# Expert pick expansion on TensorE: one product over 128 partitions for two tokens, against one product over 64 partitions for each token

## Chip, cores and metric

The kernel runs on one core of one Trainium2 chip. The metric is the device time of one execution in microseconds (us); the kernel before takes 1248.16 us (median of three runs). The engines are named as in the profile: PE is TensorE's products, PEld its loads of stationary operands, DVE is VectorE, ACT is ScalarE, POOL is GpSimd, SP is SyncE.

## What is computed

For each of 16 batches of 256 tokens with 256 features: a cross-attention layer with a causal mask and a residual, then a feed-forward layer of 4096 small experts (product keys). Cut to the second part, where the change lies:

```python
xn = _rmsnorm(_layernorm(x), norm_w)                 # x after attention
q = (xn @ w_q.T).reshape(b, t, 8, 2, 128)
s1, i1 = top_k(q[..., 0, :] . keys[:, :, 0, :], 8)   # 64 keys a side, 8 heads
s2, i2 = top_k(q[..., 1, :] . keys[:, :, 1, :], 8)
fs, pk = top_k(s1[..., :, None] + s2[..., None, :], 8)
fi = expert index (i1 * 64 + i2) at pk               # 64 picks a token
hidden = gelu(xn . expert_down[fi]) * relu(fs)
out = x + sum over the picks of hidden * expert_up[fi]
```

The kernel doesn't gather experts. It computes all 4096 products of a token with `expert_down`, and multiplies each by a weight that is the sum of the pick scores of that expert (zero for an expert that wasn't picked). The tensor of these weights, `s_all`, is what the changed code makes.

## The kernel before

Everything stays in the core's memory after a setup of some 130 us. The batches then run through a pipeline written out by hand: a pass `it` is 16 slots `k`, and in a slot each engine's program holds, in a fixed order, its part of four batches at once. Stage "front" is the attention and the key search of batch `it`, "pick" finds and expands the picks of batch `it - 1`, "dense" and "tail" run the expert products of batch `it - 2` and finish batch `it - 3`. Engines meet by semaphores only; each engine works through its own list in order. A full pass is about 68 us, and there are 19 passes; the stage "pick" is in passes 1 to 16, "dense" starts in pass 2 (a full one is `it` 2 to 15; 16 lacks "front").

In a slot with all stages TensorE runs 24 products of 256 columns and one of 512 for the dense stage (lines L1006, L988, L990, L1012), some of the front (L1057 to L1119), and in slots 8 to 15 (`S_AT`) the expansion of one group of `GT` = 16 token positions (L1038).

The expansion. A batch has 256 tokens, as two halves `t` = 0, 1 of 128. `picks` holds, for a token, 64 picks: a code of the partition, a code of the column `j` and a weight in two float16 parts (high and low). At slot 5 (`TURN_AT`) four transposes (L1024) put them the other way: partition `t * 64 + pick`, column = position in the half. ScalarE copies them into `codes_t` (L463) and `weights_t` (L468). So one position `c` stands for two tokens: the rows 0 to 63 are the picks of token `c` of half 0, the rows 64 to 127 those of token `c` of half 1.

For each group `g` VectorE's `one_hot` (slots 7 to 14, `HOT_AT`) writes three tiles: `hot_a` (L796: 16 positions x 128, one where the partition code matches), `hot_j` (L800: 16 x 32, one where the column code matches) and `hot_b` (L805: `hot_j` times the weights). As both tokens share the contraction over 128 rows, `hot_b` has for each position and weight part 64 columns, 32 for each token `z`, and `weights_t` carries zeros for the rows of the other token. `hot_a` and `hot_b` have two buffers each.

TensorE then does 32 products for a group (16 positions, 2 weight parts): stationary `hot_a` (128 x 128), moving `hot_b` (128 x 64). Positions 0 to 7 go to one PSUM bank (`s_ps[0]`), 8 to 15 to the other. ScalarE copies both banks into `s_all` (L481, two instructions of 128 x 512). Group `g` on TensorE waits for `hot_ready` (VectorE) and for `s_stored` (ScalarE's copy of the group before); `hot_a` of group `g` waits for `s_filled` of group `g - 2`, as tile buffers come free.

Of the kernel before, what the change touches and what calls it, by code (L numbers as in the profile page):

```python
# [6 lines left out]
def cross_attention_and_expert_ffn(  # L7
# [27 lines left out]
    F32, F16 = mybir.dt.float32, mybir.dt.float16  # L35
    U16, I32 = mybir.dt.uint16, mybir.dt.int32
    ALU = mybir.AluOpType
    ACT = mybir.ActivationFunctionType
    X = mybir.AxisListType.X

    P = 128
    NBATCH, NTOK, D = x.shape
    NT = NTOK // P
# [3 lines left out]
    NPICK = NHEAD * K  # L47
# [3 lines left out]
    NSIM = 2 * NHEAD * NKEY  # L51
    BANK = 512
    GT = 16
    HG = GT // 2
    NG = P // GT
    SLOTS = NPAIR
    TURN_AT = 5
# [23 lines left out]
    with es:  # L81

        def sb(name, shape, dt=F32):
            return es.enter_context(nc.sbuf_tensor(name, shape, dt))
# [48 lines left out]
        wexp = sb("wexp", [P, NT])  # L133
        winv = sb("winv", [P, NT])
        codes_t = sb("codes_t", [P, 2, P, 2], F16)
        weights_t = sb("weights_t", [P, P, 2, NT, 2], F16)
        token_scale = sb("token_scale", [P, 3, NT])
        hot_a = sb("hot_a", [P, 2, GT, P], F16)

        hot_b = sb("hot_b", [P, 2, GT, 2, NT * NE], F16)  # L140
        hot_j = sb("hot_j", [P, GT, NE], F16)

        work = hot_a[:, 0].rearrange("p c t -> p (c t)")
# [219 lines left out]
        def _(pool):  # L363
# [3 lines left out]
            st.add(nc.gpsimd.memset(minus16[:], 0.0))  # L367
            st.add(nc.gpsimd.memset(causal[:], 0.0))
            st.add(nc.gpsimd.memset(ident_bf[:], 0.0))
            st.add(nc.gpsimd.memset(weights_t[:].rearrange("p c q t e -> p (c q t e)"), 0.0))  # L370
            st.add(nc.gpsimd.iota(col[:], [[1, P]], base=0, channel_multiplier=0,
                                  allow_small_or_imprecise_dtypes=True))
            st.add(nc.gpsimd.iota(ranks[:], [[1, K], [0, 2]], base=0, channel_multiplier=0,
# [35 lines left out]
        def _(act):  # L409
# [22 lines left out]
            def body(it, stages):  # L432
                for k in range(SLOTS):
# [16 lines left out]
                    if "pick" in stages:  # L450
                        b = it - 1
                        if k == 0:
                            act.wait_ge(sims_used, (b + 1) * NT)
                            after(act, picks_ready, b)
                            nc.scalar.activation(
                                top_at16[:],
                                top_at[:].rearrange("p s t h k -> p k (s t h)").unsqueeze(3).to_broadcast(
                                    [P, K, 2 * NT * NHEAD, 2]), ACT.Copy).then_inc(top_at16_ready, 1)
                        if k == TURN_AT:
                            act.wait_ge(picks_turned, b + 1)  # L460
                            after(act, hot_ready, b * NG)
                            turned = s_ps[0][:].bitcast(F16)
                            nc.scalar.activation(  # L463
                                codes_t[:].rearrange("p q t e -> p (q t) e"),
                                turned[:, 0 : 2 * P].unsqueeze(2).to_broadcast([P, 2 * P, 2]), ACT.Copy)
                            for t in range(NT):
                                rows = slice(t * NPICK, (t + 1) * NPICK)
                                w = nc.scalar.activation(  # L468
                                    weights_t[rows, :, :, t, :],
                                    turned[rows, 2 * P : 4 * P].rearrange("p (q t) -> p t q", q=2).unsqueeze(  # L470
                                        3).to_broadcast([NPICK, P, 2, 2]), ACT.Copy)
                            w.then_inc(picks_t_ready, 1)
                        if k in S_AT:
                            g = S_AT.index(k)
                            if g == 0:
                                after(act, w_ready, (b - 1) * NPAIR)
                            act.wait_ge(s_filled, b * NG + g + 1)
                            tiles = s_all[:, (it + 1) % 2].rearrange("p j (t n) -> p t j n", t=NT)
                            for half in range(2):
                                at = g * GT + half * HG  # L480
                                s = nc.scalar.activation(  # L481
                                    tiles[:, :, :, at : at + HG],
                                    s_ps[half][:].rearrange("p (n t j) -> p t j n", t=NT, n=HG), ACT.Copy,
                                    scale=s_scale[:, 0:1])
                            s.then_inc(s_stored, 1)
                    if "front" in stages:
# [74 lines left out]
        def _(dve):  # L561
# [226 lines left out]
            def one_hot(g, b, hot):  # L788

                if g == 0:  # L790
# [10 lines left out]
                    hot_j[:].rearrange("p t (c e) -> p t c e", e=2), every(1, NE),  # L801
                    pairs(col[:, 0:NE]).unsqueeze(1).to_broadcast([P, GT, NE // 2, 2]), ALU.is_equal))
                hot.met()
                runs = [P, GT, 2 * NT, NE]
                nc.vector.tensor_tensor(  # L805
                    hot_b[:, g % 2].rearrange("p t q (z c) -> p t (q z) c", z=NT),
                    hot_j[:].unsqueeze(2).to_broadcast(runs),
                    weights_t[:, cols].rearrange("p t q z e -> p t (q z) e").unsqueeze(3).to_broadcast(
                        [P, GT, 2 * NT, NE // 2, 2]), ALU.mult).then_inc(hot_ready, 1)

            def times_weight(it, k):

# [107 lines left out]
        def _(pe):  # L920
# [73 lines left out]
            def body(it, stages):  # L994
                for k in range(SLOTS):
# [21 lines left out]
                    if "pick" in stages:  # L1017
# [9 lines left out]
                        if k in S_AT:  # L1027
# [4 lines left out]
                            else:  # L1032
                                pe.wait_ge(s_stored, b * NG + g)
                            for i in range(GT):

                                o = s_ps[i // HG][:, i % HG * NT * NE : (i % HG + 1) * NT * NE]
                                for part in range(2):
                                    m = mm(o, hot_a[:, g % 2, i, :], hot_b[:, g % 2, i, part, :],  # L1038
                                           start=(part == 0), stop=(part == 1))
                            m.then_inc(s_filled, 1)  # L1040
                    if "front" in stages:
                        front(it, k)
# [103 lines left out]
```

## Time and profile before

| | us |
|---|---|
| median of three runs | 1248.16 (1247.35 to 1249.68) |
| the profiled execution's own time | 1250.31 |
| its span, first to last instruction | 1248.5 |
| PE / PEld busy | 1114.5 / 923.8 |
| DVE busy | 1055.5 |
| ACT busy | 839.6 |
| POOL busy | 57.5 |

The profiled execution is 2.15 us above the median of the runs, and its time is 1.8 us above its span. Busy times are sums over the whole span; PE's ends are modelled, and its products overlap in the pipeline, so one product's duration is much longer than the distance to the next one's start.

### The profile page before, as it was taken

The numbers are of one execution on the slowest core, as the hardware profiler recorded it, in microseconds if no ns is written. First come the engines' busy times: TensorE is split into PE (matmuls) and PEld (weight loads), VectorE is DVE, ScalarE is ACT, GpSimd is POOL, SyncE is SP. The second block draws the span as 40 slices with busy tenths as digits, with TensorE's granted clock in tenths as the row PEclk, the third lists the DMA queues.
The fourth block names the chain that finished last, engine by engine and source line by source line (L and its number), as shares of the span: only waits on it lengthen the run. The fifth ranks groups of instructions, "written<-read, shape, count | busy, mean of one in ns | idle before, by whom it ended". The sixth has DMA issues, their size and how long they took to land.

```text
span 1248.5 us, 30557 instructions
## 1 busy us (share of the span) xinstructions
PE 1114.5 (89%) x11848; PEld 923.8 (74%) x11848; DVE 1055.5 (85%) x3863; ACT 839.6 (67%) x1664; POOL 57.5 (5%) x33
## 2 busy tenths in 40 slices
PE   7006449999999999999999999999999999998998
PEld 5004337888888888888888888888888888887887
DVE  1099898989989898989898998989898989899732
ACT  2007257777777777777777777777777777776775
POOL 1424240000000000000000000000000000000000
PEclk9557679999999999999999999999999999999999
DMA  9900000000000000000000000000000000000000
GB/s 232 184 0 1 17 1 18 2 27 2 27 2 1 27 2 27 2 27 2 27 2 27 2 27 2 2 27 2 27 2 27 2 27 2 11 1 11 2 10 9
DMA packets 25808, 26.46 MB, mean 21 GB/s; under 512 B 1216, under 2 KB 25664, under 8 KB 25664
## 3 DMA queue, kind: packets, MB, share of 16 engines
q1 hardware_dynamic: 25664, 24.52, 8.1%
q8 instruction: 93, 1.52, 0.5%
q14 instruction: 51, 0.42, 0.1%
HBM read 20.32 MB, written 4.19 MB: 20 GB/s over the span
## 4 chain that ended last, share of the span: by engine, by line
PE 64%; DVE 18%; ACT 8%; issue 5%; SPq 4%; DMA 1%; ACTq 0%; DVEq 0%
PE bank L1006 21%; PE bank L988 12%; PE bank L1038 9%; PE bank L990 6%; PE bank L1119 6%; PE bank L1012 3%; DVE hot_a L796 3%; SPq L315 3%; DVE hot_b L805 2%; PE bank L1076 2%; PE bank L1103 2%; ACT bank L439 2%; ACT L504 1%; PE bank L1083 1%; PE bank L1057 1%
## 5 line engine op out<-in xcount | busy, mean ns | idle before, releaser
L1006 PE MATMUL bank<-z,down_t 128*128 128x256 f16 x3072 | 379.5, 274 | 8.5 <-ACT w_lo L429 8.5
L988 PE MATMUL bank<-up,w_hi 128*128 128x256 f16 x2048 | 349.7, 273 | 1.9 <-DVEq L839 1.9
L1006 PEld LDWEIGHTS bank<-z,down_t 128*128 128x128 f16 x3072 | 292.6, 98 | 65.9 <-ACT w_lo L429 20.4
L439 ACT ACTIVATE bank<-bank,gelu_scale 128x256 f32<-128x256 f32 x512 | 207.7, 444 | 175.6 <-PE bank L1006 173.2
L990 PE MATMUL bank<-up,w_lo 128*128 128x256 f16 x1024 | 279.5, 273 | 0.0
L819 DVE TENSOR_TENSOR bank<-bank,s_all 128x512 f32<-128x512 f32 x256 | 177.5, 693 | 88.5 <-ACT bank L439 83.2
L988 PEld LDWEIGHTS bank<-up,w_hi 128*128 128x128 f16 x2048 | 199.6, 98 | 49.8 <-issue 2.1
L481 ACT ACTIVATE s_all<-bank,s_scale 128x512 f32<-128x512 f32 x256 | 161.9, 684 | 81.8 <-PE bank L1038 80.8
L422 ACT ACTIVATE w_hi<-bank 128x512 f16<-128x512 f32 x256 | 154.9, 605 | 32.1 <-DVE bank L819 31.6
L1038 PE MATMUL bank<-hot_b,hot_a 128*128 128x64 f16 x4096 | 143.7, 195 | 29.4 <-DVE hot_b L805 25.4
L1038 PEld LDWEIGHTS bank<-hot_b,hot_a 128*128 128x128 f16 x4096 | 138.4, 99 | 39.0 <-DVE hot_b L805 33.5
L805 DVE TENSOR_TENSOR hot_b<-hot_j,weights_t 128x2048 f16<-128x2048 f16 x128 | 158.6, 1239 | 4.4
L796 DVE TENSOR_TENSOR hot_a<-codes_t,col 128x2048 f16<-128x2048 f16 x128 | 157.2, 1228 | 2.2 <-PE bank L1038 2.1
L429 ACT ACTIVATE w_lo<-bank 128x512 f16<-128x512 f32 x256 | 153.0, 598 | 1.0 <-PE bank L1012 1.0
L990 PEld LDWEIGHTS bank<-up,w_lo 128*128 128x128 f16 x1024 | 100.2, 98 | 11.8
L1119 PE MATMUL bank<-keys_q,z 128*128 128x512 f16 x384 | 96.1, 389 | 7.4 <-DVE z L891 7.4
L1012 PE MATMUL bank<-w_hi,minus 128*128 128x512 f16 x256 | 97.3, 380 | 4.0 <-ACT w_hi L422 3.3
L702 DVE FIND_INDEX8 top_at<-top,sims 128x8 uint16<-128x64 f32 x512 | 100.1, 219 | 0.0
L704 DVE MAX8 top<-sims 128x8 f32<-128x64 f32 x512 | 67.8, 210 | 0.7 <-ACT sims L416 0.4
L1057 PE MATMUL bank<-ident,normed 128*128 128x128 f32 x128 | 20.7, 286 | 53.4 <-DVE normed L565 53.4
L1119 PEld LDWEIGHTS bank<-keys_q,z 128*128 128x128 f16 x384 | 34.1, 100 | 40.8 <-issue 11.4
L800 DVE TENSOR_TENSOR hot_j<-codes_t,col 128x512 f16<-128x512 f16 x128 | 57.4, 449 | 0.0
(125 smaller groups left out, 1087.3 us busy)
## 6 DMA issues: line engine op xcount, KB each, us to landing
x_in<-in_x SPq DMA_DIRECT2D x16, 256.0 KB, 3.2
q_t<-in_ctx SPq DMA_DIRECT2D x16, 256.0 KB, 3.1
s_all<-in_L_ffn_expert_down SPq DMA_DIRECT2D x2, 2048.0 KB, 23.3
s_all<-in_L_ffn_expert_up SPq DMA_DIRECT2D x2, 2048.0 KB, 32.4
out_dram<-x SPq DMA_DIRECT2D x16, 256.0 KB, 2.2
up<-in_L_ffn_w_q SPq DMA_DIRECT2D x1, 2048.0 KB, 10.5
up<-in_L_ffn_keys SPq DMA_DIRECT2D x2, 256.0 KB, 5.9
up<-in_L_xattn_w_q SPq DMA_DIRECT2D x1, 256.0 KB, 2.9
```

What stands on the lines that cost most here:

```text
L422: nc.scalar.activation(w_hi[:, n % WBUF].rearrange("p e t -> p (e t)"), h_ps[n % HBUF][:], ACT.Copy).then_inc(w_hi_ready, 1)
L429: nc.scalar.activation(w_lo[:, n % WBUF].rearrange("p e t -> p (e t)"), h_ps[n % HBUF][:], ACT.Copy).then_inc(w_lo_ready, 1)
L439: g = nc.scalar.activation(tile, tile, ACT.Gelu, scale=gelu_scale[:, 2 * k + e : 2 * k + e + 1])
L481: s = nc.scalar.activation(tiles[:, :, :, at : at + HG], s_ps[half][:].rearrange("p (n t j) -> p t j n", t=NT, n=HG), ACT.Copy, scale=s_sc ...
L796: hot.add(nc.vector.tensor_tensor(hot_a[:, g % 2].rearrange("p t (c e) -> p t c e", e=2), every(0, P), pairs(col[:]).unsqueeze(1).to_broad ...
L805: nc.vector.tensor_tensor(hot_b[:, g % 2].rearrange("p t q (z c) -> p t (q z) c", z=NT), hot_j[:].unsqueeze(2).to_broadcast(runs), weights ...
L819: nc.vector.tensor_tensor(tile, tile, s_all[:, of % 2, 2 * j : 2 * j + 2, :].rearrange("p e t -> p (e t)"), ALU.mult).then_inc(w_ready, 1)
L988: mm(acc[t], w_hi[:, (n - UP_LAG) % WBUF, e, cols], up[:, 2 * j + e, part, :], start=(j == 0 and e == 0 and t == 0 and part == 0), stop=Fa ...
L990: u = mm(acc[t], w_lo[:, (n - UP_LAG) % WBUF, e, cols], up[:, 2 * j + e, 0, :], start=False, stop=last, skip_group_check=True)
L1006: h = mm(h_ps[n % HBUF][:, e * NTOK : (e + 1) * NTOK], down_t[:, gp, a, j * P : (j + 1) * P], z16[:, (it + 1) % 3, zp, a, :], start=(e == ...
L1038: m = mm(o, hot_a[:, g % 2, i, :], hot_b[:, g % 2, i, part, :], start=(part == 0), stop=(part == 1))
L1119: m = mm(f_ps[c][:, :], z16[:, b % 3, zp, a, t * P : (t + 1) * P], keys_q[:, kp, a, c * BANK : (c + 1) * BANK], start=(j == 0), stop=(j == ...
```

## The change

One product per token. The contraction of a product runs over the 64 rows of its own token, so `hot_b` needs no columns for the other token: it halves to 16 x 2 x 32, and `weights_t` halves too and needs no zeros. A group has 64 products (16 positions, 2 weight parts, 2 tokens) with 32 columns each in place of 32 with 64. Token half 0 uses rows 0 to 63 and writes bank `s_ps[0]`, half 1 uses rows 64 to 127 and writes `s_ps[1]`; the two alternate. `hot_a` and `hot_j` stay as they are.

```diff
-        weights_t = sb("weights_t", [P, P, 2, NT, 2], F16)
+        weights_t = sb("weights_t", [P, P, 2, 2], F16)
-        hot_b = sb("hot_b", [P, 2, GT, 2, NT * NE], F16)
+        hot_b = sb("hot_b", [P, 2, GT, 2, NE], F16)
...
-            st.add(nc.gpsimd.memset(weights_t[:].rearrange("p c q t e -> p (c q t e)"), 0.0))
...
-                            for t in range(NT):
-                                rows = slice(t * NPICK, (t + 1) * NPICK)
-                                w = nc.scalar.activation(
-                                    weights_t[rows, :, :, t, :],
-                                    turned[rows, 2 * P : 4 * P].rearrange("p (q t) -> p t q", q=2).unsqueeze(
-                                        3).to_broadcast([NPICK, P, 2, 2]), ACT.Copy)
+                            w = nc.scalar.activation(
+                                weights_t[:],
+                                turned[:, 2 * P : 4 * P].rearrange("p (q t) -> p t q", q=2).unsqueeze(
+                                    3).to_broadcast([P, P, 2, 2]), ACT.Copy)
...
-                            for half in range(2):
-                                at = g * GT + half * HG
+                            for t in range(NT):
                                 s = nc.scalar.activation(
-                                    tiles[:, :, :, at : at + HG],
-                                    s_ps[half][:].rearrange("p (n t j) -> p t j n", t=NT, n=HG), ACT.Copy,
+                                    tiles[:, t, :, g * GT : (g + 1) * GT],
+                                    s_ps[t][:].rearrange("p (n j) -> p j n", n=GT), ACT.Copy,
...
-                runs = [P, GT, 2 * NT, NE]
+                runs = [P, GT, 2, NE]
                 nc.vector.tensor_tensor(
-                    hot_b[:, g % 2].rearrange("p t q (z c) -> p t (q z) c", z=NT),
-                    hot_j[:].unsqueeze(2).to_broadcast(runs),
-                    weights_t[:, cols].rearrange("p t q z e -> p t (q z) e").unsqueeze(3).to_broadcast(
-                        [P, GT, 2 * NT, NE // 2, 2]), ALU.mult).then_inc(hot_ready, 1)
+                    hot_b[:, g % 2], hot_j[:].unsqueeze(2).to_broadcast(runs),
+                    weights_t[:, cols].unsqueeze(3).to_broadcast([P, GT, 2, NE // 2, 2]), ALU.mult).then_inc(hot_ready, 1)
...
                             for i in range(GT):
-
-                                o = s_ps[i // HG][:, i % HG * NT * NE : (i % HG + 1) * NT * NE]
                                 for part in range(2):
-                                    m = mm(o, hot_a[:, g % 2, i, :], hot_b[:, g % 2, i, part, :],
-                                           start=(part == 0), stop=(part == 1))
+                                    for t in range(NT):
+                                        rows = slice(t * NPICK, (t + 1) * NPICK)
+                                        m = mm(s_ps[t][:, i * NE : (i + 1) * NE], hot_a[rows, g % 2, i, :],
+                                               hot_b[rows, g % 2, i, part, :], start=(part == 0), stop=(part == 1))
```

On TensorE, in a slot of a full pass that holds a group and a quarter of the key search (`z` with `keys_q`), the list before reads:

```order
L990 MATMUL bank<-up,w_lo 128x256
L1038 MATMUL bank<-hot_b,hot_a 128x64 [waits s_stored,hot_ready]
L1038 MATMUL bank<-hot_b,hot_a 128x64 x31
L1119 MATMUL bank<-keys_q,z 128x512 [waits copied]
L1119 MATMUL bank<-keys_q,z 128x512 x5
L1006 MATMUL bank<-z,down_t 128x256 [waits w_lo_ready]
```

The same place in the changed kernel, where the line numbers are 7 lower:

```order
L983 MATMUL bank<-up,w_lo 128x256
L1031 MATMUL bank<-hot_b,hot_a 128x32 [waits s_stored,hot_ready]
L1031 MATMUL bank<-hot_b,hot_a 128x32 x63
L1112 MATMUL bank<-keys_q,z 128x512 [waits copied]
L1112 MATMUL bank<-keys_q,z 128x512 x5
L999 MATMUL bank<-z,down_t 128x256 [waits w_lo_ready]
```

Nothing is in another place; the waits are the same, and the group has twice the products at half the columns. Each product is issued with its own load of `hot_a`, before and now.

On VectorE, one group of `one_hot` and what stands around it in the slot, before:

```order
L819 TENSOR_TENSOR bank<-bank,s_all 128x512 [waits gelu_ready]
L796 TENSOR_TENSOR hot_a<-codes_t,col 128x2048 [waits s_filled]
L800 TENSOR_TENSOR hot_j<-codes_t,col 128x512 [waits hot_ready]
L805 TENSOR_TENSOR hot_b<-hot_j,weights_t 128x2048 [waits dve_hot]
L565 TENSOR_SCALAR normed<-x_in,mean_var,rstd 128x256 [waits front_filled]
```

and in the changed kernel:

```order
L812 TENSOR_TENSOR bank<-bank,s_all 128x512 [waits gelu_ready]
L791 TENSOR_TENSOR hot_a<-codes_t,col 128x2048 [waits s_filled]
L795 TENSOR_TENSOR hot_j<-codes_t,col 128x512 [waits hot_ready]
L800 TENSOR_TENSOR hot_b<-hot_j,weights_t 128x1024 [waits dve_hot]
L560 TENSOR_SCALAR normed<-x_in,mean_var,rstd 128x256 [waits front_filled]
```

The order is the same there too; only the last tile's size changes, 2048 to 1024.

## Rows read from the trace of the kernel before

**Rows 1.** Page: busy time by engine; granted clock in 40 slices.
```profile
PE 1114.5 (89%) x11848; PEld 923.8 (74%) x11848; DVE 1055.5 (85%) x3863; ACT 839.6 (67%) x1664; POOL 57.5 (5%) x33
PEclk9557679999999999999999999999999999999999
```
**Rows 2.** Windows: PE, PEld, DVE, ACT, POOL busy (count), clock, DMA share, GB/s.
```profile
150.00:190.00 40.00, 20.39 (x294) 14.95 (x294) 39.33 (x107) 17.34 (x26) 13.13 (x5) 0.72 0.00 1
240.00:1200.00 960.00, 945.98 (x10437) 791.93 (x10435) 875.07 (x3304) 712.94 (x1415) 0.00 (x0) 1.00 0.04 12
```
**Rows 3.** Timeline, PE: start, length, products; a slot, then one line 12 passes apart.
```profile
703.29 1.10 PE L1038 MATMUL bank<-hot_b,hot_a 128*128 128x64 f16 x32
704.22 1.46 PE L1119 MATMUL bank<-keys_q,z 128*128 128x512 f16 x6
705.51 1.47 PE L1006 MATMUL bank<-z,down_t 128*128 128x256 f16 x12
706.82 0.38 PE L1012 MATMUL bank<-w_hi,minus 128*128 128x512 f16 x1
...
277.64 0.39 PE L1024 MATMUL bank<-ident,hot_a 128*128 128x128 f16 x4
...
1089.35 0.39 PE L1024 MATMUL bank<-ident,hot_a 128*128 128x128 f16 x4
```
**Rows 4.** Waits, 240 to 1200: us in total, times, longest.
```profile
ACT s_all L481 <- PE bank L1038: 52.0, 90, 0.7
PE bank L1006 <- ACT w_lo L429: 7.9, 13, 0.6
PE bank L1038 <- DVE hot_b L805: 0.2, 1, 0.2
```
**Rows 5.** Groups by line and form: busy, mean ns of one; idle before, its releaser.
```profile
L1038 PE MATMUL bank<-hot_b,hot_a 128*128 128x64 f16 x4096 | 143.7, 195 | 29.4 <-DVE hot_b L805 25.4 <-ACT s_all L481 2.5
L1038 PEld LDWEIGHTS bank<-hot_b,hot_a 128*128 128x128 f16 x4096 | 138.4, 99 | 39.0 <-DVE hot_b L805 33.5 <-issue 3.1
L481 ACT ACTIVATE s_all<-bank,s_scale 128x512 f32<-128x512 f32 x256 | 161.9, 684 | 81.8 <-PE bank L1038 80.8
L805 DVE TENSOR_TENSOR hot_b<-hot_j,weights_t 128x2048 f16<-128x2048 f16 x128 | 158.6, 1239 | 4.4
L758 DVE TENSOR_TENSOR hot_a<-hot_a 128x1024 f16<-128x1024 f16 x16 | 11.1, 692 | 0.6
L468 ACT ACTIVATE weights_t<-bank 64x512 f16<-64x512 f16 x32 | 18.9, 590 | 0.2
```
**Rows 6.** Timeline, PEld and PE: float32 products of the setup; two loads after a wait.
```profile
24.30 7.25 PE L954 MATMUL bank<-up 128*128 128x64 f32 x64
14.26 1.99 PE L1076 MATMUL bank<-normed_t,wqk 128*128 128x256 f32 x8 [0.74 <-ACT normed_t L416]
...
357.08 0.11 PEld L1038 LDWEIGHTS bank<-hot_b,hot_a 128*128 128x128 f16 x2 [0.40 <-DVE hot_b L805]
```
**Rows 7.** Timeline of pass 1: PE's first and last group, VectorE's first.
```profile
154.00 1.89 PE L1038 MATMUL bank<-hot_b,hot_a 128*128 128x64 f16 x32 [12.08 <-DVE hot_b L805]
186.84 1.89 PE L1038 MATMUL bank<-hot_b,hot_a 128*128 128x64 f16 x32 [4.97 <-DVE hot_b L805]
...
151.13 1.22 DVE L796 TENSOR_TENSOR hot_a<-codes_t,col 128x2048 f16<-128x2048 f16 x1
```
**Rows 8.** Waits, 1138 to 1156, the start of pass 16.
```profile
PE bank L988 <- DVEq L839: 1.9, 1, 1.9
PE bank L1012 <- ACT w_hi L422: 1.4, 2, 1.2
```
**Rows 9.** Timeline of the start; the page's instruction queue.
```profile
1.42 0.95 POOL L370 MEMSET weights_t<- 128x1024 f16 x1
4.81 1.57 PEld L928 LDWEIGHTS bank<-ident,up 128*128 128x128 f32 x8 [4.81 <-DMA up<-in_L_xattn_w_k]
q8 instruction: 93, 1.52, 0.5%
```

More of the change, by code:

```diff
@@ L53, in cross_attention_and_expert_ffn @@
     GT = 16
-    HG = GT // 2
     NG = P // GT
```

## The prediction, as it was put on record

> **What bounds the kernel now.** I read the page first: the busy shares of all engines are high, and TensorE is granted nearly full speed from the seventh of the 40 slices on, so its products run at the upper of its two levels, 2.4 GHz [rows 1]. An average over the span doesn't say which engine a stage waits for, so I cut the span into windows [rows 2]. From 240 to 1200 us PE is busy for 945.98 of 960 us, at a granted clock of 1.00. The waits of that stretch [rows 4] say the same: the largest one that stops PE's products is 7.9 us in 13 pieces, for ScalarE; for VectorE's `hot_b` PE waits 0.2 us in all, while ScalarE waits 52.0 us for PE's groups. Passes keep a strict beat: from the transposes at 277.64 to those 12 passes later at 1089.35 it is 67.64 us a pass [rows 3]. So from pass 2 on, time added to or taken from TensorE's list goes into the result one to one, and VectorE, busy for 875.07 of those 960 us, has 9% to spare.
>
> Two places differ. In pass 1 (150 to 190 us) there is no dense work yet: VectorE is busy for 39.33 of 40 us and PE for 20.39 [rows 2], and PE's first and last groups wait 12.08 and 4.97 us for `hot_b` [rows 7]. At the start of pass 16, where TensorE no longer has attention products to do, PE waits 1.9 us and 1.4 us for work that VectorE finishes late [rows 8].
>
> **What a product costs.** A product's recorded length (195 ns on average for the groups, [rows 5]) is its way through the pipeline. What counts is the distance between starts, which the timeline gives [rows 3]: 32 products of 64 columns from 703.29 to 704.22, 29 ns each; 6 of 512 columns to 705.51, 215 ns; 12 of 256 to 706.82, 109 ns. These lie on a line: columns / 2.4 GHz plus 2.5 ns. Each of these distances includes a load of 128 x 128 weights, which was hidden behind the product before it.
>
> **The products, changed.** A group has 64 products of 32 columns in place of 32 of 64: the same 2048 columns, but 64 loads and 64 fixed parts. No row shows a product over 64 rows, or one of 32 columns, so I bound the distance from both sides.
> - Above: 29 ns as today [rows 3], if halving the columns bought nothing. A group would take 64 x 29.1 = 1.86 us against 0.93.
> - The line, for 32 columns: 13.3 + 2.5 = 15.8 ns, 1.01 us a group.
> - Below: two halves at work at once, half of what one takes alone, about 8.5 ns and 0.54 us a group.
>
> Between these I look at the load, because a product this short may not hide it. The setup has such a case [rows 6]: 64 float32 products of 64 columns take 7.25 us, 113 ns each, though their columns need at most 62 ns, by the 1.99 us that 8 float32 products of 256 columns take. The loads set that beat. For float16 the load is much shorter: two of them behind a wait last 0.11 us together [rows 6] and one lasts 99 ns on average [rows 5], so the second started some 10 to 15 ns after the first. With 15 ns for the load and most of the fixed 2.5 ns the distance is 17 ns, and a group takes 64 x 17 = 1.09 us. I take this value: it is the nearest to the line with the load counted, and it gives nothing for the two halves overlapping and charges nothing for the change of shape. That is +0.158 us a group. Of the 16 passes with groups 15 run on TensorE's beat, with 8 groups each: 120 x 0.158 = **+19.0 us**.
>
> **VectorE.** `hot_b` falls from 128 x 2048 at 1239 ns to 128 x 1024; an operation of that size and type takes 692 ns [rows 5]. At best it saves 0.62 us (half), at worst nothing, if the new shape of its operands ran slower; I take 0.54 us. In the 14 full passes and most of the last this buys nothing, as TensorE's list covers it. In pass 1 it counts: eight `hot_b` stand in VectorE's list before PE's last group starts at 186.84 [rows 7], and VectorE doesn't pause: 8 x 0.54 = **-4.3 us**. In pass 16 the two waits of 1.9 and 1.4 us [rows 8] are for work behind eight groups of `one_hot`, which end 4.3 us earlier: **-3.3 us**. Together 0 to -8.
>
> **ScalarE.** Two writes of `weights_t` on 64 partitions at 590 ns [rows 5] become one on 128; at worst that costs as much as the two, at best it saves one, 16 times. In full passes it lies beside TensorE's work, in pass 1 VectorE reaches the first `one_hot` at 151.13 [rows 7], far behind it: 0. The two copies of a group stay 128 x 512 at 684 ns [rows 5]; only the order of reading within a bank changes, and ScalarE's 712.94 of 960 us [rows 2] leave room for any small difference. `s_filled` and `s_stored` stand where they did; ScalarE and `hot_a` of the next group but one are released 0.16 us later within a slot of 5 us: 0.
>
> **Setup and code.** POOL's `memset` of 0.95 us goes, but TensorE's first load waits until 4.81 us for a DMA [rows 9]: 0. TensorE's stream grows by 4096 products and 4096 loads, a third; the queue that fetches instructions moved 1.52 MB at 0.5% of the DMA engines' time [rows 9]. In a group instructions must arrive every 8.5 ns in place of 14.5; no row shows that rate, and where it failed the distance would grow towards today's (rival 2).
>
> **The sum.** 1250.3 us (the profiled execution's own time) + 19.0 - 4.3 - 3.3 = 1261.7. That execution is 2.15 us above the median, so against it: **1259.6 us**, 0.9% slower. By the line alone (15.8 ns) it would be 1250, by 18.5 ns 1271: the forecast's own range. The sign turns at 15.5 ns.
>
> **Rivals.**
> 1. *The halves run side by side* (faster). Products on rows 0 to 63 and on rows 64 to 127 share neither rows nor bank, and neither do their loads. If a product on one half starts while the other half still loads or streams, two products take the 17 ns of one: 0.54 us a group, 120 x -0.386 = -46.3, with -7.6 from VectorE: 1194 us. At 12.8 ns, about half of that overlap, it is 1227. VectorE would stay under its limit: 61.7 us a pass by its 875.07 of 960, less 4.3, in a pass of 64.6. Against it: loads may still go in one after the other, 10 to 15 ns apart, and then it stops near my value. It decides below 15.5 ns. The Trainium skill, "TensorEngine Tiling (Array Packing)", Tiling Modes, says that tiles operate independently and load and multiply in parallel.
> 2. *The columns don't matter* (much slower). If a product, its load and its issue cost the same at 32 columns as at 64, the distance stays 29 ns: 120 x 0.93 = +111.6, less 7.6: 1352 us; at 22.5 ns, half way, it is 1301. For it: all rows lie at 64 columns or more, so the line may end there. Against it: two loads 10 to 15 ns apart. The Trainium skill, the same page, Instruction Overhead, states a fixed cost of about 60 cycles: one column takes as long as 60, and one shouldn't split a dimension that is already small. By that, as an estimate, 25 ns a product and 1321 us; the trace's distances, all at 64 columns or more, can't contradict it.
> 3. *TensorE empties at each change of shape* (slower). If a product over 64 rows can't start until those over 128 rows have left the pipeline, each group pays twice the time that a product is still under way when the next may start, 195 - 29 = 0.166 us: 240 x 0.166 = +39.8 on the forecast, 1299 us. Every row of before has 128 rows, so none speaks for or against it. The same page of the Trainium skill, Key Properties, says that a change of mode drains the engine.
>
> **Chances.** Forecast 0.32, rival 1 0.28, rival 2 0.20, rival 3 0.20. Faster by over 0.2% (2.5 us, about what a measurement of this kernel can tell): 0.26 from rival 1 and 0.04 from the forecast's lower end, 0.30. Within 0.2%: 0.10, from the same end and the edge of rival 1. Slower: 0.60. Range 1205 to 1325: below it lies the fuller overlap of rival 1 (0.10), above it the last third of rival 2's way from 17 to 29 ns (0.08).
>
> **What the profile will show.** The length of a group of 64 products in a full pass: 1.09 us by the forecast, 0.54 to 0.8 by rival 1, 1.4 to 1.86 by rival 2; by rival 3 a gap before the first product and behind the last, with a normal beat between. A beat of passes of 68.9 us in place of 67.64. `hot_b` at 0.69 us. PE still busy for over 98% of 240 to 1200 us with no wait for `hot_b`; pass 1 shorter by 4 us. I am wrong if the distance isn't 15.5 to 18.5 ns, if PE waits for another engine in full passes, or if the granted clock there falls from 1.00.

## The result and the profile after

The changed kernel takes 1245.84 us (median, 1244.51 to 1246.85) against 1248.40 us for the kernel before on the same chip, 14 executions each: a ratio of 0.9976 with a 95% interval of 0.9968 to 0.9983. A second comparison on another occasion gave 1245.36 against 1248.79, 0.9972 (0.9962 to 0.9982). The prediction was 1259.6 us. The change is a gain of 0.2 to 0.3% where a loss of 0.9% was forecast, and every term of the sum has to be looked at again.

The page and the groups of after, which answer to [rows 1], [rows 5] and [rows 9]:

```profile
PE 1119.2 (90%) x15944; PEld 904.3 (73%) x15944; DVE 992.5 (80%) x3863; ACT 827.2 (67%) x1648; POOL 54.7 (4%) x32
q8 instruction: 125, 2.05, 0.7%
...
L1031 PE MATMUL bank<-hot_b,hot_a 64*128 64x32 f16 x8192 | 123.8, 174 | 23.4 <-DVE hot_b L800 23.0 <-ACT s_all L476 0.4
L800 DVE TENSOR_TENSOR hot_b<-hot_j,weights_t 128x1024 f16<-128x1024 f16 x128 | 92.2, 720 | 4.4
```

VectorE is 63.0 us lighter. PE has 4096 products more, and its busy time rises by 4.7 us only. The windows and waits of the full passes, which answer to [rows 2] and [rows 4]:

```profile
150.00:190.00 40.00, 24.72 (x580) 16.24 (x581) 39.14 (x139) 21.96 (x34) 11.87 (x5) 0.68 0.01 2
240.00:1200.00 960.00, 949.57 (x14075) 775.34 (x14068) 815.34 (x3267) 700.78 (x1401) 0.00 (x0) 1.00 0.04 13
...
ACT s_all L476 <- PE bank L1031: 57.6, 102, 0.7
DVE hot_a L791 <- PE bank L1031: 19.6, 32, 0.9
PE bank L999 <- ACT w_lo L427: 8.0, 13, 0.6
```

TensorE is still the engine that sets the beat, at a granted clock of 1.00, and no PE wait for `hot_b` is left. VectorE now waits more for TensorE (`hot_a`, 19.6 us in place of 2.1), which costs nothing while it has 15% to spare.

The timeline of a slot in a full pass, PE, which answers to [rows 3] (start, length, products), and the transposes of one pass and of the pass 12 later:

```profile
704.15 0.27 PE L983 MATMUL bank<-up,w_lo 128*128 128x256 f16 x1
704.26 0.38 PE L981 MATMUL bank<-up,w_hi 128*128 128x256 f16 x2
704.48 0.27 PE L983 MATMUL bank<-up,w_lo 128*128 128x256 f16 x1
704.69 0.96 PE L1031 MATMUL bank<-hot_b,hot_a 64*128 64x32 f16 x64
705.58 1.47 PE L1112 MATMUL bank<-keys_q,z 128*128 128x512 f16 x6
706.89 1.47 PE L999 MATMUL bank<-z,down_t 128*128 128x256 f16 x12
...
272.28 0.39 PE L1017 MATMUL bank<-ident,hot_a 128*128 128x128 f16 x4
...
1087.26 0.39 PE L1017 MATMUL bank<-ident,hot_a 128*128 128x128 f16 x4
```

From the group's first start to the next line it is 0.89 us, and not the 1.09 of the forecast. But the group starts 0.21 us after the last product ahead of it, where a product of 256 columns is normally followed after 0.11 (704.15 to 704.26): 0.10 us are lost when the shape changes from 128 to 64 rows. The change back also delays the second product behind the group by 0.01 us: L1112 to L999 is 1.31 us, against 1.29 before. The beat of the full passes is 814.98 / 12 = 67.92 us a pass against 67.64 before.

The queue of loads shows what is lost on the way in. One load of before, then two of after:

```profile
703.18 1.08 PEld L1038 LDWEIGHTS bank<-hot_b,hot_a 128*128 128x128 f16 x32
...
704.68 0.86 PEld L1031 LDWEIGHTS bank<-hot_b,hot_a 64*128 64x128 f16 x64 [0.21 <-issue]
705.58 0.33 PEld L1112 LDWEIGHTS bank<-keys_q,z 128*128 128x128 f16 x3
```

Before, the first load of a group starts 0.11 us ahead of its product (703.18 to 703.29), beside the last product ahead of the group. After, it starts 0.01 us ahead, and the queue of loads stands idle for 0.21 us without a wait for another engine. Across the change of shape the load doesn't run ahead of its product.

Pass 1, first and last group, which answer to [rows 7]:

```profile
151.76 1.03 PE L1031 MATMUL bank<-hot_b,hot_a 64*128 64x32 f16 x64 [10.78 <-DVE hot_b L800]
181.19 1.03 PE L1031 MATMUL bank<-hot_b,hot_a 64*128 64x32 f16 x64 [4.58 <-DVE hot_b L800]
```

**Where the 5.2 us between the two profiled executions come from** (1250.31 and 1245.07 us), cut at the transposes that begin a batch's expansion (the raw starts of L1024 and L1017): setup -1.0, pass 1 -4.66 (71.32 to 66.66), the 13 full passes behind it +3.55 in all, the start of pass 16 -3.13 (66.03 to 62.90), the rest -0.1. The medians differ by 2.6 us only, and the windows around the start of pass 16 show most of the reason. First before, then after (length, PE, PEld, DVE, ACT, POOL busy, clock, DMA share, GB/s):

```profile
1144.00:1146.00 2.00, 0.84 (x7) 0.37 (x4) 1.94 (x4) 0.91 (x3) 0.00 (x0) 1.00 0.00 0
1146.00:1148.00 2.00, 0.15 (x2) 0.05 (x2) 1.82 (x6) 1.50 (x4) 0.00 (x0) 1.00 0.00 0
1148.00:1150.00 2.00, 2.00 (x13) 1.54 (x14) 1.97 (x4) 0.00 (x0) 0.00 (x0) 0.67 0.42 139
1150.00:1152.00 2.00, 2.00 (x11) 1.34 (x10) 1.90 (x9) 0.00 (x0) 0.00 (x0) 0.50 0.00 0
1152.00:1154.00 2.00, 2.00 (x18) 1.56 (x17) 1.76 (x7) 1.53 (x4) 0.00 (x0) 0.98 0.01 4
```

```profile
1142.30:1144.30 2.00, 0.42 (x3) 0.03 (x1) 1.88 (x5) 1.76 (x4) 0.00 (x0) 1.00 0.00 0
1144.30:1146.30 2.00, 1.88 (x18) 1.71 (x19) 1.90 (x3) 0.05 (x1) 0.00 (x0) 1.00 0.37 131
```

Before, PE was idle for 3.0 of 4 us and then ran at the lower of its two levels (0.50 is 1.2 GHz) for over 3 us: 2 x 0.33 + 2 x 0.50 + 2 x 0.02 = 1.7 us lost. After, it was idle for 1.7 us and the clock stayed. So of the 3.13 us the clock is 1.7 and what is gone of the waits 1.4. Experiment 8 bears this out: it has before's one-hots in that stretch, its profiled execution has no fall there, and the stretch takes 64.36 us, 1.7 less than before's 66.03. The setup (which differs by a few us among all the kernels below) and this fall of the clock aren't the change's doing for certain; without them the trace gives -4.66 + 3.55 - 1.4 = -2.5 us, which is the difference of the medians.

### The profile page after: what moved, and what is told of

Read it like the earlier page. It is cut to its first block, busy times and chain, and to the rows that moved or that the text cites. A ratio compares the mean times of both kernels' runs of the same rounds, so it can differ in the third digit from the quotient of the medians.

```text
span 1243.2 us, 38732 instructions
## 1 busy us (share of the span) xinstructions
PE 1119.2 (90%) x15944; PEld 904.3 (73%) x15944; DVE 992.5 (80%) x3863; ACT 827.2 (67%) x1648; POOL 54.7 (4%) x32
## 3 DMA queue, kind: packets, MB, share of 16 engines
q8 instruction: 125, 2.05, 0.7%
## 4 chain that ended last, share of the span: by engine, by line
PE 75%; DVE 10%; ACT 7%; SPq 4%; issue 3%; DMA 1%; DVEq 0%; ACTq 0%
PE bank L999 25%; PE bank L981 16%; PE bank L1031 8%; PE bank L983 8%; PE bank L1112 7%; PE bank L1005 4%; SPq L314 3%; PE bank L1069 2%; PE bank L1096 2%; PE bank L1050 2%; ACT L499 1%; PE bank L1076 1%; DVE hot_a L791 1%; ACT w_lo L427 1%; ACT bank L437 1%
## 5 line engine op out<-in xcount | busy, mean ns | idle before, releaser
L999 PE MATMUL bank<-z,down_t 128*128 128x256 f16 x3072 | 379.6, 274 | 8.5 <-ACT w_lo L427 8.5
L999 PEld LDWEIGHTS bank<-z,down_t 128*128 128x128 f16 x3072 | 291.6, 98 | 67.3 <-ACT w_lo L427 20.8
L791 DVE TENSOR_TENSOR hot_a<-codes_t,col 128x2048 f16<-128x2048 f16 x128 | 159.7, 1248 | 20.9 <-PE bank L1031 20.6
L1031 PEld LDWEIGHTS bank<-hot_b,hot_a 64*128 64x128 f16 x8192 | 111.1, 93 | 53.2 <-DVE hot_b L800 27.9
L1031 PE MATMUL bank<-hot_b,hot_a 64*128 64x32 f16 x8192 | 123.8, 174 | 23.4 <-DVE hot_b L800 23.0
L1112 PE MATMUL bank<-keys_q,z 128*128 128x512 f16 x384 | 98.8, 397 | 7.4 <-DVE z L884 7.4
L800 DVE TENSOR_TENSOR hot_b<-hot_j,weights_t 128x1024 f16<-128x1024 f16 x128 | 92.2, 720 | 4.4
L1112 PEld LDWEIGHTS bank<-keys_q,z 128*128 128x128 f16 x384 | 33.6, 100 | 43.7 <-issue 13.2
L414 ACT ACTIVATE sims<-bank 128x512 f32<-128x512 f32 x64 | 38.2, 598 | 23.4 <-PE bank L1112 16.1
```

The source lines that it names most:

```text
L791: hot.add(nc.vector.tensor_tensor(hot_a[:, g % 2].rearrange("p t (c e) -> p t c e", e=2), every(0, P), pairs(col[:]).unsqueeze(1).to_broad ...
L999: h = mm(h_ps[n % HBUF][:, e * NTOK : (e + 1) * NTOK], down_t[:, gp, a, j * P : (j + 1) * P], z16[:, (it + 1) % 3, zp, a, :], start=(e == ...
L1031: m = mm(s_ps[t][:, i * NE : (i + 1) * NE], hot_a[rows, g % 2, i, :], hot_b[rows, g % 2, i, part, :], start=(part == 0), stop=(part == 1))
L1112: m = mm(f_ps[c][:, :], z16[:, b % 3, zp, a, t * P : (t + 1) * P], keys_q[:, kp, a, c * BANK : (c + 1) * BANK], start=(j == 0), stop=(j == ...
```

## The experiments

All are compared with the changed kernel's 1245.84 us, or with the kernel before as it ran beside them (1248.7 to 1249.4 us).

**1. The halves in turn.**

```diff
-                            for i in range(GT):
-                                for part in range(2):
-                                    for t in range(NT):
+                            for t in range(NT):
+                                for i in range(GT):
+                                    for part in range(2):
```

> All 32 products of token 0 are issued first and then all 32 of token 1, so that consecutive products lie on the same half of the rows; everything else is the changed kernel. Theory (two halves work side by side; a product of 32 columns occupies its own half for 25 ns, and neighbours on different halves overlap): 64 x 25 ns = 1.60 us a group in place of 0.80, +0.80 us x 120 groups = +96 us, about 1340 us. Rival (12.5 ns is simply what a product of 32 columns costs, whichever half it lies on): the order does not matter, 1246 us.

Measured: 1329.74 us (1329.32 to 1330.79), ratio to before 1.0649 (1.0629 to 1.0668). A group and the next line of PE:

```profile
731.32 1.68 PE L1031 MATMUL bank<-hot_b,hot_a 64*128 64x32 f16 x64
732.93 0.66 PE L1050 MATMUL bank<-ident,normed 128*128 128x128 f32 x4
```

The same 64 products take 1.61 us in place of 0.89. In the changed kernel the single records start alternately 3 to 4 and 21 to 22 ns apart; here they are 25 ns apart, but for a few where one half hands over to the other. The halves do work side by side: a product holds its own half for some 25 ns, and its neighbour on the other half starts 4 ns after it.

**2. Products of 32 columns over whole rows.**

```diff
-                                    for t in range(NT):
-                                        rows = slice(t * NPICK, (t + 1) * NPICK)
-                                        m = mm(s_ps[t][:, i * NE : (i + 1) * NE], hot_a[rows, g % 2, i, :],
-                                               hot_b[rows, g % 2, i, part, :], start=(part == 0), stop=(part == 1))
+                                    m = mm(s_ps[part][:, i * NE : (i + 1) * NE], hot_a[:, g % 2, i, :],
+                                           hot_b[:, g % 2, i, part, :], start=True, stop=True)
```

> 32 products of 32 columns over all 128 rows in a group, alternating between the two banks, in place of 64 over 64 rows. The two tokens of a pair and the high and low parts are mixed up, so the computation of the picks is changed; the work of VectorE and ScalarE stays that of the changed kernel. Theory (one product costs 25 ns on the rows that it uses, and the rest of a group's time is the change of shape): 32 x 25 ns = 0.80 us and no change of shape, 0.17 us a group less than the changed kernel, over 104 to 120 groups -18 to -20 us, about 1227 us. Rival A (a product of 32 columns costs the 17 ns of the prediction and only the halves' way of working makes it 25): 0.54 us a group, -0.43 x 104 = -45 us, about 1201 us. Rival B (the overlap comes from the two banks and not from the two halves): 12.5 ns, 0.40 us, about 1187 us.

Measured: 1222.62 us (1220.52 to 1223.49). PE's timeline:

```profile
702.84 0.27 PE L983 MATMUL bank<-up,w_lo 128*128 128x256 f16 x1
702.95 0.95 PE L1029 MATMUL bank<-hot_b,hot_a 128*128 128x32 f16 x32
703.75 1.46 PE L1110 MATMUL bank<-keys_q,z 128*128 128x512 f16 x6
```

32 products in 0.80 us are 25 ns each, though consecutive ones go to different banks: the two banks alone give no overlap, and 32 columns don't bring the 17 ns of the forecast. The group follows the product ahead of it after the normal 0.11 us. The 23.2 us between this run and the changed kernel are what the changes of shape cost: 0.19 us for each of the 120 groups on TensorE's beat, 0.10 on the way in, 0.08 on the way back and 0.01 at the second product behind.

**3. Two more changes of shape.** The group's loop is a function `expand(b, g, positions)`, called for the first half of the positions (with its waits) ahead of `product_with_up` and for the second half behind it:

```diff
+                    if "pick" in stages and k in S_AT:
...
+                        expand(b, g, range(GT // 2))
                     if lagged(stages, k, UP_LAG) and k >= S_AT[0]:
                         product_with_up(it, k)
...
+                            m = expand(it - 1, S_AT.index(k), range(GT // 2, GT))
```

> Each group's 64 products are issued in two portions of 32, one before and one after the twelve 128-row products of the up projection, so that TensorE changes its shape four times a group and not twice; nothing else changes. Theory (a change of shape there and back costs 0.17 us): +0.17 us x 120 groups = +20 us, about 1266 us. Rival (the gap ahead of a group belongs to its waits for other engines, and the one behind it to the matmul that follows, whatever its shape): 1246 us.

Measured: 1283.38 us (1282.80 to 1284.02), 37.5 us above the changed kernel, nearly twice what was expected. PE's timeline, then its wait from 240 to 1200 us:

```profile
703.59 0.38 PE L1014 MATMUL bank<-w_hi,minus 128*128 128x512 f16 x1
703.81 0.38 PE L981 MATMUL bank<-up,w_hi 128*128 128x256 f16 x2
...
714.88 0.38 PE L1014 MATMUL bank<-w_hi,minus 128*128 128x512 f16 x1
715.20 0.57 PE L992 MATMUL bank<-hot_b,hot_a 64*128 64x32 f16 x32
715.69 0.39 PE L981 MATMUL bank<-up,w_hi 128*128 128x256 f16 x2
```

```profile
PE bank L992 <- DVE hot_b L800: 11.7, 13, 1.0
```

Behind the product of 512 columns the next one normally starts after 0.22 us; a 64-row product starts after 0.32, without a wait: again 0.10. The second portion has no wait in its list at all, and it too starts 0.21 us behind a product of 256 columns (716.90 to 717.11), so the gap doesn't belong to a wait. 32 products and the way back take 0.49 us where 64 take 0.89, so a product is 12.5 ns and the way back 0.89 - 0.80 = 0.09. Two more changes are 0.10 + 0.08 (0.09 less the 0.0125 of an ordinary start) + 0.01 behind, 0.19 x 120 = 23 us. The rest is a wait that I had not foreseen: the first portion stands earlier in PE's list, so the first group of every pass waits 0.9 us for `hot_b`, 11.7 us in the window. Together 35 of the 37.5.

**4. Half the columns.**

```diff
-                                        m = mm(s_ps[t][:, i * NE : (i + 1) * NE], hot_a[rows, g % 2, i, :],
-                                               hot_b[rows, g % 2, i, part, :], start=(part == 0), stop=(part == 1))
+                                        cols = slice(part * NE // 2, (part + 1) * NE // 2)
+                                        m = mm(s_ps[t][:, i * NE : (i + 1) * NE][:, cols], hot_a[rows, g % 2, i, :],
+                                               hot_b[rows, g % 2, i, part, cols], start=True, stop=True)
```

> Each of the 64 products of a group writes 16 columns in place of 32 (the high part the first 16 of a position, the low part the last 16, without summing them), which changes the computation of the picks; everything else is the changed kernel. Theory (25 ns is a floor of a small product on its half, not a price by columns): no change, 1246 us. Rival (a pair's 25 ns is its 32 columns and a fixed part): about 18 ns a pair, 0.58 us a group, -0.22 us x 104 = -23 us, about 1223 us.

Measured: 1244.61 us (1244.20 to 1245.86). PE's timeline:

```profile
705.27 0.96 PE L1032 MATMUL bank<-hot_b,hot_a 64*128 64x16 f16 x64
706.16 1.47 PE L1113 MATMUL bank<-keys_q,z 128*128 128x512 f16 x6
```

0.89 us again: with 16 columns a product isn't cheaper than with 32. A half is held for 25 ns either way, so 25 ns is a floor.

**5. Half the weights.** The edit is shown against experiment 2's kernel:

```diff
+                                    n = P if g == 0 else P // 2
-                                    m = mm(s_ps[part][:, i * NE : (i + 1) * NE], hot_a[:, g % 2, i, :],
+                                    m = mm(s_ps[part][0:n, i * NE : (i + 1) * NE], hot_a[:, g % 2, i, 0:n],
```

> As the run with 32 products of 32 columns over whole rows (1222.6 us), but in seven of eight groups each product loads 64 columns of weights in place of 128 and writes 64 partitions (the first group of a pass stays whole), which leaves out half of the picks' sums besides. Theory A (25 ns is the load of 128 columns of weights): the distance of products falls towards 12.5 ns, 0.40 us less in 112 groups, -45 us, or -25 us if these narrower products are a change of shape as well, 1178 to 1198 us. Theory B (25 ns is a fixed price of a load and a product, whatever their size): the distance stays 25 ns; 1223 us without a change of shape, 1243 us with one.

Measured: 1265.33 us (1264.50 to 1266.26), above both theories. PE's timeline:

```profile
704.89 0.27 PE L983 MATMUL bank<-up,w_lo 128*128 128x256 f16 x1
705.09 1.19 PE L1030 MATMUL bank<-hot_b,hot_a 128*64 128x32 f16 x32
706.21 1.48 PE L999 MATMUL bank<-z,down_t 128*128 128x256 f16 x12
```

The group starts 0.20 us after the product ahead of it, so a shape of 128 x 64 has the price of a change as well. And its 32 products take 1.12 us with the way back: their single records are 32 ns apart, not 25. Fewer columns of weights make a product dearer here, so nothing speaks for theory A. The Trainium skill, "TensorEngine Tiling (Array Packing)", Gotcha 2: Feature Incompatibilities, says that splitting the array by columns rules out the fast load of weights; the 32 ns agree with that in direction. If so, these loads are of another kind than those of 128 columns, and the run doesn't rule out that the 25 ns are the time of such a load. What sets the floor stays open.

**6. VectorE's part alone.** The tiles of the changed kernel, the 32 products of before:

```diff
+                                o = s_ps[i // 8][:, i % 8 * NT * NE : (i % 8 + 1) * NT * NE]
...
+                                    m = mm(o, hot_a[:, g % 2, i, :], hot_b[:, g % 2, i].rearrange("p q c -> p (q c)"),
+                                           start=(part == 0), stop=(part == 1))
```

> VectorE's and ScalarE's half of the change alone: the one-hots without the zeros, but 32 products of 64 columns over all 128 rows as before the change (each product mixes the two tokens of a pair and the high and low parts, so the computation of the picks is changed). Theory (the parts add up: a group takes from the last matmul ahead of it to the first behind it 1042 ns in this form against 913 ns for 32 columns over whole rows, at 1222.6 us): 1222.6 + 128 x 0.129 = 1239 us, 9 us below the kernel before. Rival (VectorE's saving is worth something only with the other half of the change): 1248 us.

Measured: 1237.09 us (1236.00 to 1241.52) against 1249.39, -12.3 us. The transposes of two passes, 12 apart:

```profile
274.82 0.39 PE L1017 MATMUL bank<-ident,hot_a 128*128 128x128 f16 x4
1082.92 0.39 PE L1017 MATMUL bank<-ident,hot_a 128*128 128x128 f16 x4
```

This profiled execution is the slowest of the four (1241.52 us, the others 1236.00 to 1237.26), with the clock at 0.50 for over 3 us at the start of pass 16 and a longer setup (140.28 us to the first transposes, 138.68 before); the beat of the full passes isn't touched by either. It is 808.10 / 12 = 67.34 us a pass, 0.30 less than before. The lighter one-hots are worth something in the full passes too, where the prediction gave them nothing. The wait that goes stood in before's trace, in the waits of 240 to 1200 us:

```profile
PEld bank L1038 <- DVE hot_b L805: 5.2, 13, 0.5
```

It is the queue of loads that waited, 0.4 us ahead of the first group of each pass; a load of that wait is the last row of [rows 6].

**7. TensorE's part alone.** Before's tiles with the zeros, and 64 products:

```diff
+                                    for t in range(NT):
+                                        rows = slice(t * NPICK, (t + 1) * NPICK)
+                                        m = mm(s_ps[t][:, i * NE : (i + 1) * NE], hot_a[rows, g % 2, i, :],
+                                               hot_b[rows, g % 2, i, part, t * NE : (t + 1) * NE], start=(part == 0), stop=(part == 1))
```

> TensorE's half of the change alone, on the kernel before: its one-hots with the zeros stay, and 64 products over 64 rows and 32 columns take the place of the 32, each half reading its own 32 of the 64 columns; the result is the reference's. Theory (a group takes 1102 ns in place of 1042, with the change of shape in it): 0.060 us x 128 = +8 us at the most, and +4 us if the longer groups hide the waits for VectorE, 1252 to 1256 us. Rival (17 ns a product and no price of a change of shape, as in the prediction): +19 us, 1267 us.

Measured: 1258.16 us (1254.04 to 1258.72) against 1249.39, +8.8 us, ratio 1.0071 (1.0058 to 1.0085), 2 us above the range expected and 9 below the rival. The other way round, the changed kernel less experiment 6 is 1245.84 - 1237.09 = +8.75 (two occasions, between which the kernel before differed by 1.0 us). The two parts add up: -12.3 + 8.8 = -3.5, with -2.6 and -3.4 measured for both. In the profiled execution (1254.04, the fastest of five) PE was idle for 2.9 us at the start of pass 16 as before, and the clock didn't fall:

```profile
1149.00:1151.00 2.00, 0.91 (x6) 0.31 (x4) 1.97 (x5) 1.10 (x3) 0.00 (x0) 1.00 0.00 0
1151.00:1153.00 2.00, 0.20 (x2) 0.22 (x3) 1.82 (x5) 1.31 (x3) 0.00 (x0) 1.00 0.00 0
1153.00:1155.00 2.00, 2.00 (x21) 1.78 (x20) 1.93 (x5) 0.00 (x0) 0.00 (x0) 1.00 0.41 139
```

So an idle stretch of that length is followed by the lower level in one execution and not in another; what the other four executions (1257.19 to 1258.72) lost besides is not in a trace.

**8. The changed form in passes 1 and 16 only.** Both forms stand in the program, chosen by batch (`b in (0, NBATCH - 1)`), with a second, light tile of weights:

```diff
+                if b in APART:
+                    nc.vector.tensor_tensor(
+                        packed(g), hot_j[:].unsqueeze(2).to_broadcast([P, GT, 2, NE]),
+                        weights_p[:, cols].unsqueeze(3).to_broadcast([P, GT, 2, NE // 2, 2]),
+                        ALU.mult).then_inc(hot_ready, 1)
```

> The changed form for the first and the last batch only (passes 1 and 16, where VectorE's one-hots are on the path), the form of before for the fourteen between; the result is the reference's. Theory (the gain of the change lies in those two passes, 4.7 and 3.1 us in the traces, and the passes between only lose): 1248.4 - 7.8 = 1240.6 us. Rival (the gain of the two passes needs the lighter one-hots in the passes next to them): no gain, 1246 to 1248 us.

Measured: 1244.29 us (1243.12 to 1244.90) against 1249.39, -5.1 us; 7.8 were expected. Pass 1 gave its part (66.78 us between transposes). The wait at the start of pass 16 is still there:

```profile
PE bank L1032 <- ACT w_hi L428: 1.4, 2, 1.2
```

It comes ahead of batch 15's groups. What makes it late are the one-hots of the pass before, and those were still the heavy ones: in experiment 6, where they are light, PE has no such wait. The other part of the expected 3.1 us, 1.7, was the fall of the clock in before's profile.

**9. A candidate: the light form for the first group of every pass as well.**

```diff
+    def apart(b, g):
+        return g == 0 or b in (0, NBATCH - 1)
...
+                                act.wait_ge(picks_t_ready, b + 1)
+                                for t in range(NT):
+                                    rows = slice(t * NPICK, (t + 1) * NPICK)
+                                    w = nc.scalar.activation(weights_t[rows, :, :, t, :], weights_p[rows], ACT.Copy)
+                                w.then_inc(zeros_kept, 1)
```

> The changed form for all groups of passes 1 and 16 and for the first group of each pass between; the form of before for the other seven. ScalarE writes the light weights first and then copies them, half by half, into the tile with the zeros. The result is the reference's. Theory (in each full pass of before TensorE's loads wait 0.4 us for hot_b ahead of the first group, which is 0.30 us of its beat; a light first group takes that wait away and costs one pair of changes of shape, 0.07 us): 67.65 - 0.30 + 0.07 = 67.42 us a pass, -3 us against the kernel that is packed in passes 1 and 16 only, about 1241 us. Rival (the wait moves to the second group, whose one-hots are heavy again, or ScalarE's two copies are late): 1244 us or more.

Measured: 1241.13 us (1240.10 to 1242.82) against 1248.79, ratio 0.9937 (0.9923 to 0.9950). The changed kernel, run beside it, gave 1245.36, 0.9972 (0.9962 to 0.9982), so this one is ahead of both. Its transposes, 12 passes apart:

```profile
271.96 0.39 PE L1048 MATMUL bank<-ident,hot_a 128*128 128x128 f16 x4
1081.25 0.39 PE L1048 MATMUL bank<-ident,hot_a 128*128 128x128 f16 x4
```

809.29 / 12 = 67.44 us a pass, with 67.42 expected: the wait doesn't move to the second group.

## Why the prediction was wrong, step by step

- **What bounds the kernel**: TensorE's list in the full passes, VectorE in pass 1. That held for the list: experiments 1 to 3 went into the time almost one to one with the length of a group. It didn't hold ahead of the first group of each full pass, where TensorE waits for VectorE (see below).
- **The products (+19.0 us)**: this is the larger of the two terms that failed; it measured +8.8 (experiments 6 and 7). It held two errors of opposite sign. The distance of 17 ns was too long for two halves and too short for one: a product holds its half for 25 ns, and two halves overlap, 12.5 ns a product, 0.80 us a group. And the change of shape, charged at nothing, costs 0.19 us a group. From the last product ahead of a group to the line behind it that is 0.21 + 0.89 = 1.10 us against 0.11 + 0.93 = 1.04 before: +0.06, and with the 0.01 at the second product behind +0.07, where +0.158 was forecast; 120 x 0.07 is +8.4. The 17 ns came from two loads behind a wait that started 10 to 15 ns apart [rows 6]. The changed kernel's records show the same 15 ns between the first two loads of a half, then 29 to 30 once and 25 for all others: what was read as the pace of loads is the first distance behind a stop.
- **The rivals** were priced as if only one could hold, and the truth was a part of all three. Rival 1's overlap is real (experiment 1), but not at half of 17 ns. Rival 2's floor is real, at 25 ns (experiments 1, 2 and 4); it holds for each half and not for the engine. Rival 3's price of a change is real (experiments 2 and 3), at 0.19 us a group in place of 0.33. That TensorE empties isn't shown: the loads of the new shape don't run ahead, but a product's recorded end is modelled. The Trainium skill, "TensorE: Matmul & The Clock Gate", states both distances: starts never closer than about 25 ns (Wait — 56ns, not 53.3ns?), and tiles on different rows starting about 4 ns after one another (The mechanism). The 25 ns of experiment 2 and the 4 ns of the changed kernel's records agree. By these two figures of the Trainium skill alone a group is, as an estimate, 32 x 25 ns = 0.80 us.
- **VectorE in pass 1 (-4.3 us)**: -4.66 in the trace, -4.4 in a second profile of the changed kernel (66.89 us between the transposes), as forecast; `hot_b` took 0.69 us in the full passes, 0.53 less than before's 1.23 there.
- **VectorE in pass 16 (-3.3 us)**: the size (-3.13) came out right by luck, the mechanism only by half. Of the two waits of [rows 8] that of 1.4 us is gone; the one of 1.9 us stays, at 1.7. The remaining 1.7 us of the profile is the clock, which fell in before's profiled execution.
- **VectorE in the full passes (0)**: the second term that failed. It is worth 0.30 us a pass (experiment 6), some 4 us, and experiment 9 takes it back with the first group alone. I had read PE's wait for `hot_b` (0.2 us in 960, [rows 4]) and not that of the queue of loads, 5.2 us.
- **ScalarE, setup, code (0)**: no sign against them. The queue of instructions moved 2.05 MB in place of 1.52 and no row shows a wait for it. The setup was 1.0 us shorter in the profiled execution, which lies within what it varies among the kernels here.

The sign needed both failed terms. With +8.8 for the products the forecast would have been 1249.4 us, with -4.2 for the full passes (14 at 0.30) 1255.4, both above the 1248.15 that it started from; with the two together it is 1245.2, where 1245.84 was measured.

Cut as the trace is, with the measured sizes: 13 full passes at 8 x 0.07 - 0.30 = +0.26 us are +3.4 (+3.55 in the trace); less 4.66 in pass 1, and less 1.4 in the stretch to the start of pass 16, which holds the groups of pass 15, that is -2.7 us, with -2.6 and -3.4 measured.

## What to carry to other kernels

For very short products, price three things separately, as they may all hold at once: the floor of a product on its rows, the overlap of neighbours on different rows, and the change of shape on the way in and out. Here 64 products on half the rows lose against 32 over whole rows: the group itself is 0.13 us shorter (0.80 against 0.93) and the two changes cost 0.19. As an estimate from these figures, splitting rows would pay from about 94 such products in a row on; no run here has a longer row in the full passes. The gain came from the lighter work of another engine. When TensorE waits, read the waits of its loads as well as those of its products, and where a saving is needed only at the first group of a pass, pay for it only there.

## What the hardware showed unexpectedly

- Products of 32 columns start 25 ns apart, on whole rows and on one half; alternating halves give 12.5 ns each, with 32 columns and with 16.
- A change between 128 and 64 rows costs 0.10 us on the way in, whether behind 256 columns or 512, and 0.08 on the way back, with 0.01 more at the second product. On the way in, the first load of weights no longer starts 0.11 us ahead of its product. A 128 x 64 shape pays for a change too, and its products of 32 columns are 32 ns apart in place of 25.
- At the start of pass 16, where PE is idle for 1.7 to 3.0 us, the clock fell to 0.50 for over 3 us in the profiled executions of before and of experiments 2, 6 and 9, and stayed at 1.00 in those of the changed kernel and of experiments 4, 7 and 8. It fell behind 1.9 us of idle time in experiment 6 and stayed behind 2.9 us in experiment 7, so the length of the idle time alone doesn't tell. A fall cost 1.7 us in before's profile, and a profile that holds one differs from the median for that reason alone.
